# Class rows of layer 1 by four batches, a separate tile for part of y, two fp32 chunks of h, and batch 6's statistics on ScalarE

**Profile.** How to read it: one execution, slowest core, us unless ns; L and a number is a source line. 1 busy time by engine, 2 the same in 40 slices (tenths; PEclk the granted TensorE clock), 3 DMA queues, 4 the chain that set the end, 5 groups by cost and what they waited for, 6 DMA issues and landing times.

```text
span 477.1 us, 7535 instructions
## 1 busy us (share of the span) xinstructions
PE 428.4 (90%) x2220; PEld 176.6 (37%) x2220; DVE 398.5 (84%) x689; ACT 303.3 (64%) x645; POOL 216.9 (45%) x905
## 2 busy tenths in 40 slices
PE   0653799999988799999999999999999999999996
PEld 0121343344333343344343443344334434444432
DVE  5899998988899998999899998999899838854363
ACT  3875588888778678667877679677766742014400
POOL 2435646283736435643736363844555243314200
PEclk9995899999999999999999999999999999999999
DMA  7990000068303392066603590069304400340026
GB/s 300 364 408 37 0 1 2 1 264 291 153 0 136 130 334 109 1 265 193 248 0 155 194 359 3 5 260 313 130 0 178 176 2 0 155 162 38 0 91 263
DMA packets 19401, 68.21 MB, mean 143 GB/s; under 512 B 1824, under 2 KB 2464, under 8 KB 19360
## 3 DMA queue, kind: packets, MB, share of 16 engines
q1 hardware_dynamic: 19360, 67.73, 37.9%
HBM read 34.17 MB, written 33.55 MB: 142 GB/s over the span
## 4 chain that ended last, share of the span: by engine, by line
PE 51%; DVE 23%; POOL 8%; ACT 7%; issue 7%; POOLq 1%; DMA 1%; SPq 0%; DVEq 0%
PE ps L427 41%; PE ps L438 5%; DVE hl L1060 5%; DVE bn L1038 4%; DVE hl L1069 4%; ACT hl L629 3%; DVE xs L1085 3%; POOL gat L828 2%; ACT hf L608 2%; ACT hl L617 2%; PE pm L469 2%; PE pm L456 1%; DVE idx L1109 1%; DVE fv L1101 1%; PE pm L489 1%
## 5 line engine op out<-in xcount | busy, mean ns | idle before, releaser
L427 PE MATMUL ps<-hl,wh 128*128 128x512 f16 x1024 | 307.6, 382 | 21.9 <-DVE wl L1242 11.3
L427 PE MATMUL ps<-hl,wl 128*128 128x512 f16 x512 | 195.1, 381 | 0.0
L427 PEld LDWEIGHTS ps<-hl,wh 128*128 128x128 f16 x1024 | 94.5, 99 | 154.3 <-issue 36.3
L1069 DVE SCALAR_TENSOR_TENSOR hl<-ps,hl 128x1024 f16<-128x1024 f32 (+1 forms) x73 | 76.2, 1086 | 28.2 <-ACT hl L629 28.1
L629 ACT ACTIVATE hl<-ps 128x512 f16<-128x512 f32 x128 | 74.4, 594 | 37.9 <-PE ps L438 37.8
L608 ACT ACTIVATE hf<-xs,nbias,rstd 128x1024 f32<-128x1024 f32 x64 | 79.2, 1237 | 22.8 <-POOL nbias L814 17.7
L1060 DVE TENSOR_TENSOR hl<-hf,hl 128x1024 f16<-128x1024 f32 x64 | 76.8, 1210 | 16.1 <-ACT hl L617 15.9
L1085 DVE SCALAR_TENSOR_TENSOR xs<-ps,sc,xs 128x1024 f32<-128x1024 f32 (+1 forms) x71 | 78.9, 1137 | 5.9 <-PE ps L438 5.9
L427 PEld LDWEIGHTS ps<-hl,wl 128*128 128x128 f16 x512 | 50.4, 98 | 61.3 <-issue 1.4
L617 ACT ACTIVATE hl<-hf 128x1024 f16<-128x1024 f32 x64 | 67.6, 1056 | 2.0
L1038 DVE BATCH_NORM_STATS2 bn<-xs 128x6 f32<-128x512 f32 x100 | 63.7, 678 | 4.5 <-DMA xs<-x_dram 4.5
(11 more groups left out here) (138 smaller groups left out, 445.4 us busy)
## 6 DMA issues: line engine op xcount, KB each, us to landing
xs<-x_dram SPq DMA_DIRECT2D x62, 512.0 KB, 7.8
out_dram<-xs SPq DMA_DIRECT2D x31, 1024.0 KB, 5.1
xs<-x_dram SPq DMA_DIRECT2D x4, 256.0 KB, 3.4
out_dram<-xs SPq DMA_DIRECT2D x4, 256.0 KB, 2.1
wt<-adj_t_dram SPq DMA_DIRECT2D x1, 256.0 KB, 10.2
b1r<-b_row_dram SPq DMA_DIRECT2D x1, 128.0 KB, 10.7
b2r<-b_row_dram SPq DMA_DIRECT2D x1, 128.0 KB, 11.4
cs<-consts_dram SPq DMA_DIRECT2D x1, 84.5 KB, 10.0
```

The costliest lines, as they stand in the source:

```text
L427: pe.matmul(bank(i, m), w[:, k, o], hl[:, slot, part, k, cols], start=(k == 0 and w is wh and part == 0), stop=False)
L1069: last = dve.scalar_tensor_tensor(hl[:, n % NHL, 1, ms, cols], banks(i, piece), 0.0, hl[:, n % NHL, 0, ms, cols], ALU.max, ALU.subtract)
```

**Starting point.**

| what | value |
|---|---|
| median of 3 runs | 479.18 us (477.37 to 479.27) |
| profiled execution, its own time | 478.91 us |
| its span | 477.1 us |
| TensorE matmul busy | 428.4 us (90%) |
| VectorE busy | 398.5 us (84%) |
| ScalarE busy | 303.3 us (64%) |
| GpSimd busy | 216.9 us (45%) |
| TensorE busy in 0 to 60 us | 28.01 us |
| in 60 to 75, 75 to 110, 110 to 150, 150 to 200 us | 15.00, 32.70, 36.52, 45.92 us |
| in 300 to 350, 350 to 400 us | 49.54, 49.43 us |

**Computes.**

```python
h = jnp.maximum(_layernorm(x, axis=-1), 0.0)
adj = _construct_adj(h, 8)                 # outer product of the means, top-k, symmetric
xr = jnp.swapaxes(h, 1, 2)
y = jax.nn.relu(_gc(xr, adj, W1, b1))      # _gc: (adj / deg) @ (x @ W.T + b)
out = x + jnp.swapaxes(_gc(y, adj, W2, b2), 1, 2)
```

**Change tried.** A unit of layer 1 is now two batches (lanes 0 and 1, or 2 and 3), one half and one output chunk m, so that the four class-row products after two units belong to four lanes. Since both chunks of h are still read when the first rows of y come, those (m = 0, half 0) go to a tile of their own, `ya`, and y's m = 0, half 1 goes into the first half's place. GpSimd's put of the neighbours' values becomes two copies per batch. The fp32 ring `hf` has two chunks in place of three; `junk` and the row tiles share one scratch tile, with waits for that. Batch 6's statistics move from VectorE to ScalarE, and some operations of the first group change their order on VectorE.

```diff
-NX, NHL, NHF = 12, 10, 3
+NX, NHL, NHF = 12, 10, 2
+TWO = 2
+QUADS = tuple((lane, half, m) for half in range(NH) for m in range(KC) for lane in (0, TWO))
...
+        ya = sb("ya", [P, GB, 2, HALF], F16)
...
+        scratch = sb("scratch", [P, 3 * S])
+        rx, rt = scratch[:, 0:S], scratch[:, S:2 * S]
...
+        junk = scratch[:, 0:2 * S].bitcast(BF16)
...
         def unit(g, i):
-            layer, u = (1, i) if i < of else (2, i - of)
-            lane, half = order(g, layer)[u]
-            return layer, FIRST[g] + lane, half
+            if i < of:
+                lane, half, m = QUADS[i]
+                return 1, FIRST[g] + lane, half, m
+            lane, half = order(g)[i - of]
+            return 2, FIRST[g] + lane, half
...
+        def y_at(n, part, half, m, count=1):
+            slots = slice(n % NHL, n % NHL + count) if count > 1 else n % NHL
+            lanes = slice(LANE[n], LANE[n] + count) if count > 1 else LANE[n]
+            if m == 0 and half == 0:
+                return ya[:, lanes, part]
+            cols = slice(0, HALF) if m == 0 else slice(half * HALF, (half + 1) * HALF)
+            return hl[:, slots, part, m, cols]
...
         def on_scalar(n):
-            return n in (NX - 2, NX - 1) or n >= NX and n == ends(GROUP[n]) - 1
+            return n in (FIRST[1] + 2, NX - 2, NX - 1) or n >= NX and n == ends(GROUP[n]) - 1
...
-            def main(layer, n, half):
+            def main(layer, n, half, rows_of=None):
...
-                    pe.wait_ge(lo2_ready, turn(1, n, half))
+                    pe.wait_ge(lo2_ready, turn(1, n, half, KC - 1))
...
+                for e in range(TWO):
+                    batch, m = (n + e, rows_of) if layer == 1 else (n, e)
...
+                            src = (hl[:, batch % NHL, part, k, cols] if layer == 1 else y_at(n, part, half, k))
+                            pe.matmul(bank(i, e), w[:, k, o], src,
...
+            def rows1(*them):
+                g = GROUP[them[0][1]]
+                pe.wait_ge(row_w, 2 * g + 1)
+                pe.wait_ge(onehot_ready, g + 1)
+                for layer, n, half, m in them:
+                    for e in range(TWO):
+                        last = class_rows(bank(place(layer, n, half, m), e), layer, n + e, half, m)
+                    last.then_inc(l1_ps, 1)
...
-                    rows(*us[i:i + 2])
+                    rows1(*us[i:i + 2])
...
+            def y_hi(n, half, m):
+                i, g = place(1, n, half, m), GROUP[n]
+                act.wait_ge(l1_ps, turn(1, n, half, m))
+                for e in range(TWO):
+                    last = act.activation(y_at(n + e, 0, half, m), bank(i, e),
+                                          ACT.Relu, accum_out=acc[:, g % 2, half, m, LANE[n] + e:LANE[n] + e + 1])
...
+            scalar_sums(6, 0)
+            prepare()
+            scalar_squares(6)
+            root(6)
             make_h(5, 0)
-            prepare()
             make_h(5, 1)
-            root(6)
             split_rows(0)
...
-                pool.wait_ge(lo2_ready, turn(1, n, 0))
-                pool.tensor_copy(hl[:, n % NHL, :, :, U0:U0 + NU], yhl[:, LANE[n]]).then_inc(yu_put, 1)
+                pool.wait_ge(lo2_ready, turn(1, n, 0, KC - 1))
+                pool.tensor_copy(ya[:, LANE[n], :, U0:U0 + NU], yhl[:, LANE[n], :, 0]).then_inc(yu_put, 1)
+                pool.tensor_copy(hl[:, n % NHL, :, 1, U0:U0 + NU], yhl[:, LANE[n], :, 1]).then_inc(yu_put, 1)
...
+            h_lo(4, 0)
             top_e(0)
             kinds(0)
-            h_lo(4, 0)
-            stats(6, 0)
+            h_lo(4, 1)
             top_sums(0)
             u_sums(0)
-            stats(6, 1)
-            mean_var(6)
             classes(0)
             class_counts(0)
             root_inverse(6)
             rows_x(0)
-            h_lo(4, 1)
+            stats(7, 0, (0,))
             rows_t(0)
-            h_lo(5, 0)
+            stats(7, 0, (1,))
             rows_w(0)
             class_degrees(0)
             inverse_degrees(0)
-            stats(7, 0)
+            h_lo(5, 0)
             y_lo(*unit(0, 0)[1:])
             y_lo(*unit(0, 1)[1:])
+            h_lo(5, 1)
             stats(7, 1)
             mean_var(7)
-            h_lo(5, 1)
```

More of the change, by code:

```diff
@@ L141, in gnn_kernel @@
         bn = sb("bn", [P, 2, KC, 2, 6])
-        junk = sb("junk", [P, N], BF16)
         mv = sb("mv", [P, RB, KC, 2])
@@ L174, in gnn_kernel @@
         q2 = sb("q2", [P, 2, KC, GB, LANES], F16)
[L175 to L178, removed]
+        scratch = sb("scratch", [P, 3 * S])
+        rx, rt = scratch[:, 0:S], scratch[:, S:2 * S]
+        ra = scratch[:, 2 * S:5 * S // 2].bitcast(BF16)
+        rb = scratch[:, 5 * S // 2:3 * S].bitcast(BF16)
+        junk = scratch[:, 0:2 * S].bitcast(BF16)
         lw = sb("lw", [P, 2, S], BF16)
@@ L276, in front, with order, turn, both @@
             return n if n < stop else None
-        def order(g, layer):
-            return LAST if g == NG - 1 and layer == 2 else PAIRED
+        def order(g):
+            return LAST if g == NG - 1 else PAIRED
         def unit(g, i):
             of = NH * SIZES[g]
-            layer, u = (1, i) if i < of else (2, i - of)
-            lane, half = order(g, layer)[u]
-            return layer, FIRST[g] + lane, half
+            if i < of:
[3 more added lines that the diff above has]
+            return 2, FIRST[g] + lane, half
         def units(g, q):
             return [unit(g, i) for i in range(q * SIZES[g], (q + 1) * SIZES[g])] if is_group(g) else []
-        def turn(layer, n, half):
+        def turn(layer, n, half, m=0):
             g = GROUP[n]
[L294 to L300, removed]
+            if layer == 1:
+                return NH * FIRST[g] + QUADS.index((LANE[n] // TWO * TWO, half, m)) + 1
+            return NH * FIRST[g] + order(g).index((LANE[n], half)) + 1
+        def both(n):
+            return max(turn(2, n, half) for half in range(NH))
+        def place(layer, n, half, m=0):
             g = GROUP[n]
-            return NH * FIRST[g] + (layer - 1) * NH * SIZES[g] + turn(layer, n, half) - 1
+            return NH * FIRST[g] + (layer - 1) * NH * SIZES[g] + turn(layer, n, half, m) - 1
         def unit_of_place(i):
@@ L307, in unit_of_place, with bank @@
             return unit(g, i - 2 * NH * FIRST[g])
-        def bank(i, m):
-            return ps[:, (KC * i + m) % RING]
+        def bank(i, e):
+            return ps[:, (TWO * i + e) % RING]
         def pieces(i):
-            first = KC * i % RING
-            return [(0, 1), (1, 2)] if first == RING - 1 else [(0, KC)]
+            first = TWO * i % RING
+            return [(0, 1), (1, 2)] if first == RING - 1 else [(0, TWO)]
         def banks(i, piece):
-            first = (KC * i + piece[0]) % RING
+            first = (TWO * i + piece[0]) % RING
             return ps[:, first:first + piece[1] - piece[0]]
         SPARE = NH * SIZES[0] + 2
+        def y_at(n, part, half, m, count=1):
[5 more added lines that the diff above has]
+            return hl[:, slots, part, m, cols]
         def means_bank(g, half):
@@ L330, in on_scalar, with on_scalar_in @@
         def on_scalar(n):
-            return n in (NX - 2, NX - 1) or n >= NX and n == ends(GROUP[n]) - 1
+            return n in (FIRST[1] + 2, NX - 2, NX - 1) or n >= NX and n == ends(GROUP[n]) - 1
+        def on_scalar_in(g):
+            return sum(on_scalar(n) for n in range(min(FIRST[g] + NX, B)))
         def by_vector(n):
@@ L371, in _ @@
                     break
-                sp.wait_ge(done, both(2, n))
+                sp.wait_ge(done, both(n))
                 sp.dma_start(out_v[n], xs[:, n % NX]).then_inc(stored[n % NX], 16)
@@ L404, in first_means @@
                                 last.then_inc(fv_ready, 1)
-            def main(layer, n, half):
[L407 to L411, removed]
-                    pe.wait_ge(lo2_ready, turn(1, n, half))
+            def main(layer, n, half, rows_of=None):
+                cols = slice(half * HALF, (half + 1) * HALF)
+                i = place(layer, n, half, rows_of or 0)
+                if layer == 2:
+                    pe.wait_ge(lo2_ready, turn(1, n, half, KC - 1))
                     if half == 0:
-                        pe.wait_ge(yu_put, n + 1)
+                        pe.wait_ge(yu_put, KC * (n + 1))
                 if i == 0:
                     pe.wait_ge(w_ready, 1)
-                for m in range(KC):
-                    if i == SPARE and m == 0:
+                for e in range(TWO):
+                    batch, m = (n + e, rows_of) if layer == 1 else (n, e)
+                    if layer == 1:
+                        pe.wait_ge(lo_ready, KC * (batch + 1))
+                    if i == SPARE and e == 0:
                         pe.wait_ge(fv_copied, 2 * NH)
-                    was = (KC * i + m - RING) // KC
+                    was = (TWO * i + e - RING) // TWO
                     if was >= 0:
@@ L426, in main, with class_rows @@
```

(72 more changed lines are left out.)

**Predicted.** The prediction took TensorE to bound the kernel past the first two groups and summed 6.1 (class rows) + 1.4 (start) - 0.5 (costs) = 7.0 us saved, so 472.2 us, range 468.5 to 476 us.

**Outcome.** New time over old: 0.9962, so close to no change.

The changed kernel takes 477.01 us (median of 14 runs, 474.91 to 478.13), the kernel before beside it 478.58 us: a ratio of 0.9962 with a 95% interval of 0.9948 to 0.9977, by which it is 1.8 us faster. The forecast was 472.2 us, 468.5 to 476 us. The profiled execution took 475.69 us with a span of 473.9 us (before 478.91 and 477.1 us).

A forecast was written before the change was run, and what follows sets the result against it.

The forecast's parts named there:

- 6.1 us forecast for the class rows: Layer 1's class rows in four lanes: 7.0 us saved over 32 quads, less what waits in groups 0 and 1 take up.
- what leaves TensorE past group 1 leaves the time: Past the first two groups TensorE bounds the kernel, busy 49.44 of 50 us, so work taken off it shortens the time.
- four class rows in four lanes save one pass: In layer 1, four class-row products in four lanes take one pass less, 0.22 us per quad, 7.0 us over 32 quads.
- half of the saving arrives in groups 0 and 1: In groups 0 and 1 TensorE's own waits may take up half of the 1.8 us that the quads save there.
- the smaller ring of h, the tile for y and the copies cost 0.5 us: Two fp32 chunks of h, y's tile, four more GpSimd copies a group and y's later second halves: 0.5 us charged.
- the start gives 2 us, of which later waits keep 0.6: At the start TensorE's 2.41 us wait for the first class rows nearly goes, 2 us; later VectorE waits keep 0.6.
- 1.4 us of the forecast: The start's net term in the sum: 2 us gained at the first class rows, of which later waits keep 0.6.
- The strongest way to the other side: ScalarE and VectorE in lockstep, TensorE waiting 1.5 us more in each of eight groups: 484 us; slower given 0.05.

**Why the prediction was too large: VectorE kept what TensorE gave up.**

The main cause: of the 6.9 us that the changed class rows took from TensorE's busy time, most became waiting, because in groups 2 to 6 VectorE's list in order could follow TensorE by at most 0.25 us a period before it set the pace itself. The kernel went from 478.58 to 477.01 us (ratio 0.9962, 0.9948 to 0.9977; 472.2 us had been forecast). Of the 6.1 us forecast for the class rows 2.4 us came: a kernel with all of the change's start and its smaller ring of h, but the old class rows, took 479.37 us. In the three periods from group 3 to 6 the change gave 0.25 us each. With the statistics on VectorE taken over half of each block from batch 16 on, in both kernels, it gave 0.87 us each, and the changed kernel took 473.59 us.

- **That what leaves TensorE past group 1 leaves the time (the step that failed).** It was read from a busy share of 49.44 of 50 us, with VectorE at 46.69; that little room is left on VectorE was said, and no cost put on it. TensorE did set the pace from group 3 to 6: with VectorE's statistics cut in the kernel before, those three periods stayed (155.72 and 155.70 us, 51.9 us each). But VectorE's limit lay at 51.66 us, the period after the change; with its statistics cut there, it was 51.03 us. Most of what VectorE has left is round trips of its own list: it hands a batch's statistics to ScalarE and GpSimd and then stands 0.8 to 0.9 and 1.5 us a period for the rounded h that comes back. Those waits total 6.9 us from 222 to 376 us before and after alike. TensorE's new wait, 0.8 us a period, is for VectorE's pass that writes the low part of y and empties the bank. The Trainium skill, in Perfetto Trace Analysis, Identifying the Most-Contended Engine, warns that matmul busy share is not a good measure of how close TensorE is to its limit, and takes occupancy as a fair measure for VectorE: this trace agrees, as TensorE still showed 48.64 of 50 us (97%) after the change, when VectorE at 46.69 us (93%) set the pace.

- **That four class rows in four lanes save one pass (right).** Start to start of the next product fell from 0.54 to 0.32 us. The Trainium skill, in TensorEngine Tiling (Array Packing), Performance Considerations, PSUM Bottleneck, says that tiling speeds up TensorE but not the emptying of PSUM, which may become the limit; the trace agrees, as the wait that came was for VectorE's reading of the banks. In the last two stretches, from group 6 to 7 and on to the end, where VectorE has much less to do (busy 32.41 of 50.60 us in the first), the saving did arrive: 0.82 and 0.65 us.

- **That half of the saving arrives in groups 0 and 1 (wrong).** Beside the kernel with the same start and ring but the old class rows, the changed one is only 0.18 us shorter between the small fp32 product that each group has once in group 0 and that in group 1 (54.44 and 54.26 us) and 0.12 us between those of groups 1 and 2 (54.32 and 54.20 us).

- **That the smaller ring of h, the tile for y and the copies cost 0.5 us (wrong in size).** The ring of two fp32 chunks alone cost 1.8 to 2.0 us, once: added to the kernel before with only the start's part of the change it took the time from 477.38 to 479.37 us, and the stretch between groups 1 and 2 from 52.50 to 54.32 us. ScalarE stands 5.56 us for VectorE to split the chunk before, and batch 14's root and batch 15's statistics stand behind it in ScalarE's list. Moving the root (of the variance) alone ahead gained little (476.1 us), since VectorE then stood for batch 15's root; moving the statistics too took the time to 475.68 us. No cost of the separate tile for y or of the extra copies was seen, and none was measured alone.

- **That the start gives 2 us, of which later waits keep 0.6 (the net nearly right, its parts not).** With only this part of the change the kernel took 477.38 us, 1.2 us less, near the 1.4 us of the forecast, and the lead of 1.3 us in its profile lasts to the last group. But counted from the first search for the top nodes the first class rows came 1.1 us earlier, not 2, and later waits kept nothing of that, so the two misses cancelled. The 2.41 us that TensorE stood for these rows could not all be gained: in another execution with the old first group it stood 1.23 us for them, and then 1.21 us for VectorE's first splits of y.

- **The strongest way to the other side** put ScalarE and VectorE in lockstep with the two chunks in all eight groups. ScalarE's long waits for VectorE to free a chunk, 5.56 and 1.64 us, came in group 1 only; past it the profile shows none.

What stays open: the profiled executions differ by 3.2 us, the medians by 1.6 us. The start explains a part: in the profile after the first search begins at 34.31 us, in three others with the same first group 0.9 to 2.1 us later. The clock after the longer wait in group 1, told below, could be another; that it is was not shown.

**What to carry to other kernels.**

A busy share of 99% does not make an engine the only limit: before pricing a saving on it, ask whether another engine's list in order, with the waits that it causes itself, has nearly the same period. Here the shorter list on VectorE alone gave 0.02 us in three periods and the class rows alone 0.25 us in each, both together 0.88 us in each. Nor is less work on the busiest engine the only thing that shortens its stretch: in the changed kernel, with TensorE busy 48.64 of 50 us, the shorter list on VectorE took 0.63 us from each period. A run with that list cut short in both kernels prices the saving. When a ring loses a buffer, look in the list of the engine that fills it for what stands behind the first chunk that now waits.

**What the runs showed of the hardware.**

With the class rows in four lanes TensorE's wait for VectorE's low parts of y at the end of layer 1 in group 1 grew from 1.71 to between 2.12 and 2.15 us. In three of the four profiles with them the granted clock then fell to 0.50 (1.2 GHz) for a while, and the work up to the next class rows took 6.30 to 6.34 us; in the fourth it stayed at 1.00, and that work took 4.82 us. In the four profiles with the old class rows the wait was 1.71 us and the clock stayed at 1.00. So 0.44 us more of waiting came with 1.5 us more of work in some executions and not in others. Later the clock fell in one more place, behind a wait of 3.18 us in the run with batch 14's root moved; in the profile of the kernel before it fell behind the wait of 2.41 us for the first class rows (0.50 in 58 to 60 us). It stayed at 1.00 behind a wait of 2.01 us in the run with batch 15's statistics moved ahead. The Trainium skill, in TensorE: Matmul & The Clock Gate, What's actually happening, says that the gate follows how busy TensorE has been recently; the runs agree, as the half rate came only behind the longer waits.
